# Global maxima of a quantised feed-forward stage: one matmul with a repeated column as stationary in place of a transpose, a row maximum and a spreading matmul

## The chip, the cores and the metric

One core of one Trainium2 chip runs the whole program. The metric is the device time of one execution in microseconds (us); the time of a kernel is the median of its runs. Engine names below: PE is TensorE (PEld its weight loads), DVE is VectorE, ACT is ScalarE, POOL is GpSimd, SP is SyncE, whose queue issues the DMAs.

## The reference

A two-layer decoder on 2048 tokens of width 128: causal attention, cross attention, a mixture of experts, latent attention, cross attention, and last a quantised feed-forward. Each is added to its input and normalised. Only the last is touched by the change:

```python
def act_qdq(x):                       # ACT_BITS = 16, qmax = 32767
    scale = jnp.maximum(jnp.max(jnp.abs(x)) / qmax, 1e-12)
    return jnp.clip(jnp.round(x / scale), -qmax - 1.0, qmax) * scale

x = act_qdq(x)
up = act_qdq(x @ lpbq_dequant(w_up).T)
gate = act_qdq(x @ lpbq_dequant(w_gate).T)
sig = fixed_qdq_u16(jax.nn.sigmoid(gate))
gate = act_qdq(gate * sig)
o = act_qdq(gate * up)
return o @ lpbq_dequant(w_down).T
```

`act_qdq` takes the maximum over the whole tensor. So there are five points, numbered k = 0 to 4 here (x, gate, up, gate times sigmoid, gate times up), at which nothing can be quantised before the largest magnitude of all 128 partitions is known on every partition.

## The kernel before

The kernel is one function per stage, run one after the other: `causal_then_cross`, `experts`, `latent_then_cross`, `quantised`. Each engine has its own instruction stream, in the order in which the code writes it, and waits on semaphores. The last stage is `quantised` (from line 1333).

In `quantised`, tokens are cut in four chunks of 512 (NC = 4), and the inner width of 384 in three rows of 128 (NJ = 3). The state lies transposed: G (gate) and U (up) are 128 x 4 x 3 x 512, so one chunk is a tile of 128x1536, and S holds the sigmoid. Bank 7 of PSUM, `psM`, is for the maxima.

One point k goes like this. DVE takes the largest magnitude of each piece into a column of `q_parts` (`absmax`, line 1354). `scale` (lines 1483 to 1500) reduces those to one column `q_col` (128x1, line 1485). PE turns it into a row on partition 0 (`turn_max`, line 1379). DVE takes the maximum of that row, `q_one` (1x1, line 1489). PE spreads it to all partitions with a row of ones as stationary (`spread_max`, line 1384). DVE makes from it the step `q_s` and the factor `q_k`: two instructions for k = 0 (lines 1494, 1495), four linked ones for the others (lines 1497 to 1500; `link` makes DVE wait for the instruction just issued). The last of them is a tensor_tensor with the two SBUF inputs `q_t` and `unit`. It signals `scaled`, on which ACT starts the shift of the tensor by `q_k` (line 1422), which rounds it. DVE then takes the rounding constant off again (lines 1508, 1518, 1555, 1574). ACT also copies the gate and up products out of PSUM (line 1427) and makes the sigmoid (line 1431), which DVE turns to integers in two passes (lines 1512, 1513).

The order around the five points is written out by hand:
- k = 0: ahead of `turn_max(0)` PE has 16 transposes of X and 9 of the weights; ACT copies the turned weights out (line 1443) before it waits for `scaled`.
- k = 1: `turn_max(1)` and `spread_max(1)` lie in the stream of 24 gate and up products (line 1402), behind product 13 and 14; ACT copies 16 products before it waits for `scaled`.
- k = 2: between `q_col` and `q_one` DVE does `sigmoid_integers(2)`. POOL multiplies chunks 0, 1 and 2 of gate and sigmoid (line 1370); DVE takes their absmax, and does `sigmoid_integers(3)` after the first, then the product of chunk 3 itself (line 1541).
- k = 3: between `q_col` and `q_one` DVE does `up_integers(0)`, and between `q_one` and the four instructions `up_integers(1)`. In front of it stands one instruction for the unit (line 1549).
- k = 4: nothing is put between. In front of it stands the unit (line 1566). Then come the shift, the integers, 96 PE passes of the down product (line 1415), and sum, statistics and output by chunk.

Of the kernel before, what the change touches and what calls it, by code (L numbers as in the profile page):

```python
# [981 lines left out]
class Chain:  # L982
# [5 lines left out]
    def link(self, op):  # L988
        op.then_inc(self.sem, 1)
        self.n += 1  # L990
        self.eng.wait_ge(self.sem, self.n)
# [341 lines left out]
def quantised(nc, m, w, prefix):  # L1333
    with ExitStack() as ctx:
        s = m.stages.semaphores(prefix,
                       "step wT_psum wT_ready xT_psum col_psum col_ready row_ready all_psum scaled x_shifted x_ready gu_psum gu_copied"
                       " g_shifted g_int pool_int pool_product sig_ready sig_int product own_product u_shifted u_int q_shifted o_shifted"
                       " last_shifted o_ready o_last y_psum sum_done var_ready ln_done rstd_ready offset_ready act_x_new dve_x_new")
        def sb(name, shape, dt=F32):
# [34 lines left out]

        @block.tensor
        def _(pe):
            def turn_max(k):
                pe.wait_ge(s["col_ready"], k + 1)
                nc.tensor.transpose(psM[0:1, 0:P], m.q_col[:, 0:1], m.ident).then_inc(s["col_psum"], 1)  # L1379

            def spread_max(k):

                pe.wait_ge(s["row_ready"], k + 1)
                nc.tensor.matmul(psM[:, P:P + 1], m.ones_row[0:1, :], m.q_one[0:1, 0:1], start=True,  # L1384
                                 stop=True).then_inc(s["all_psum"], 1)

            for c in range(NC):
                for t in range(CT):
                    mm = nc.tensor.transpose(m.bank[c][:, t * P:(t + 1) * P], m.X[:, CT * c + t, :], m.ident)  # L1389
                mm.then_inc(s["xT_psum"], 1)  # L1390
            for n in range(3 * NJ):
                mm = nc.tensor.transpose(m.bank[4 + n // 3][:, n % 3 * P:(n % 3 + 1) * P], m.qw[:, 4 * n:4 * n + 4, :], m.ident)
            mm.then_inc(s["wT_psum"], 1)
            turn_max(0)
            spread_max(0)
            for n in range(2 * NP):
                which, j, c = n // NP, n % NP // NC, n % NC
                if n < NC:
                    pe.wait_ge(s["x_ready"], n + 1)
                    pe.wait_ge(s["wT_ready"], 3)  # L1400
                wait(pe, s["gu_copied"], n - 2)
                nc.tensor.matmul(m.bank[4 + n % 3][:, :], (w.gate, w.up)[which][:, j, :], m.xq[:, c, :], start=True,  # L1402
                                 stop=True).then_inc(s["gu_psum"], 1)
                if n == NP + 1:
                    turn_max(1)
                if n == NP + 2:
                    spread_max(1)
            for k in range(2, 5):
                turn_max(k)
                spread_max(k)  # L1410
            for c in range(NC):
                pe.wait_ge(s["o_ready"] if c < NC - 1 else s["o_last"], c + 1 if c < NC - 1 else 1)
                for t in range(CT):
                    for j in range(NJ):
                        mm = nc.tensor.matmul(m.bank[c][:, t * D:(t + 1) * D], m.G[:, c, j, t * P:(t + 1) * P], w.down[:, j, :],  # L1415
                                              start=(j == 0), stop=(j == NJ - 1))
                mm.then_inc(s["y_psum"], 1)
# [61 lines left out]
        def _(dve):  # L1479
# [3 lines left out]
            def scale(k, parts, unit, meanwhile=()):  # L1483

                v.tensor_reduce(m.q_col[:, 0:1], parts, AX.X, ALU.max).then_inc(s["col_ready"], 1)  # L1485
                for step in meanwhile[0:1]:
                    step()
                dve.wait_ge(s["col_psum"], k + 1)
                v.tensor_reduce(m.q_one[0:1, 0:1], psM[0:1, 0:P], AX.X, ALU.max).then_inc(s["row_ready"], 1)
                for step in meanwhile[1:]:  # L1490
                    step()
                dve.wait_ge(s["all_psum"], k + 1)
                if unit is None:
                    link(v.tensor_scalar(m.q_s[:, k:k + 1], psM[:, P:P + 1], 1.0 / QMAX, 1e-12, ALU.mult, ALU.max))
                    v.reciprocal(m.q_k[:, k:k + 1], m.q_s[:, k:k + 1]).then_inc(s["scaled"], 1)
                else:
                    link(v.tensor_scalar(m.q_t[:, 0:1], psM[:, P:P + 1], unit, 1.0 / QMAX, ALU.mult, ALU.mult))
                    link(v.tensor_scalar(m.q_s[:, k:k + 1], m.q_t[:, 0:1], 1e-12, None, ALU.max))
                    link(v.reciprocal(m.q_t[:, 0:1], m.q_s[:, k:k + 1]))
                    v.tensor_tensor(m.q_k[:, k:k + 1], m.q_t[:, 0:1], unit, ALU.mult).then_inc(s["scaled"], 1)  # L1500

            def piece_max(n):
                dve.wait_ge(s["gu_copied"], n + 1)
# [15 lines left out]

            link(absmax(v, m.q_parts[:, 0:1], m.X[:, :, :]))  # L1520
            scale(0, m.q_parts[:, 0:1], None)
            for c in range(NC):
                dve.wait_ge(s["x_shifted"], c + 1)
                v.tensor_scalar(m.xq[:, c, :], m.xq[:, c, :], MAGIC, None, ALU.subtract).then_inc(s["x_ready"], 1)
            for n in range(NP):
                op = piece_max(n)
            link(op)
            scale(1, m.q_parts[:, 0:NP], m.q_s[:, 0:1])
            for c in range(NC):
                gate_integers(c)  # L1530
                for n in range(NP + NJ * c, NP + NJ * (c + 1)):
# [2 lines left out]
                    link(op)  # L1534
                if c >= 2:
                    sigmoid_integers(c - 2)
            scale(2, m.q_parts[:, NP:2 * NP], m.q_s[:, 0:1], [lambda: sigmoid_integers(2)])
            for c in range(NC):
                if c >= POOL_PRODUCTS:
                    dve.wait_ge(s["sig_int"], c + 1)  # L1540
# [5 lines left out]
                    dve.wait_ge(s["product"], c + 1)  # L1546
                op = absmax(v, m.q_parts[:, c:c + 1], m.G[:, c, :, :])
            link(op)
            link(v.tensor_scalar(m.q_u[:, 0:1], m.q_s[:, 1:2], 1.0 / SIG, None, ALU.mult))
            scale(3, m.q_parts[:, 0:NC], m.q_u[:, 0:1], [lambda: up_integers(0), lambda: up_integers(1)])  # L1550
            for n, c in enumerate(ORDER):
                dve.wait_ge(s["q_shifted"], n + 1)
                if n < 2:
# [9 lines left out]
                dve.wait_ge(s["pool_product"], n + 1)  # L1563
                op = absmax(v, m.q_parts[:, c:c + 1], m.G[:, c, :, :])
            link(op)
            link(v.tensor_tensor(m.q_u[:, 1:2], m.q_s[:, 3:4], m.q_s[:, 2:3], ALU.mult))
            scale(4, m.q_parts[:, 0:NC], m.q_u[:, 1:2])
            last = m.G[:, NC - 1, :, :]
            dve.wait_ge(s["scaled"], 5)

# [65 lines left out]
def decoder(nc, x, ctxT, mask, head, mid, body, row64, out):  # L1636
    with ExitStack() as ctx:
        m = Names()

        def sb(name, shape, dt=F32):  # L1640
            return ctx.enter_context(nc.sbuf_tensor(name, shape, dt))
# [68 lines left out]
        m.meanvar16, m.offset16 = sb("meanvar16", [P, NC, CT, 2]), sb("offset16", [P, NC, CT])  # L1710
        m.lnvar16, m.rstd16 = sb("lnvar16", [P, NC, CT]), sb("rstd16", [P, NC, CT])
        m.magic = sb("magic", [P, 1])
        m.q_col, m.q_one, m.q_t, m.q_u = sb("q_col", [P, 1]), sb("q_one", [1, 1]), sb("q_t", [P, 1]), sb("q_u", [P, 2])
        m.q_s, m.q_k, m.q_parts = sb("q_s", [P, 5]), sb("q_k", [P, 5]), sb("q_parts", [P, 2 * NJ * NC])
        m.qw = sb("qw", [P, 9 * 4, 32])
        m.qwT = sb("qwT", [P, 9, D])
# [196 lines left out]
```

## Time and profile before

| | before |
|---|---|
| median of 3 runs | 655.23 us (653.45 to 656.75) |
| span of the profiled execution (the only time of its own that the page gives) | 652.6 us |
| busy PE / PEld | 533.4 us (82%) / 428.8 us (66%) |
| busy DVE / ACT / POOL | 438.5 us (67%) / 336.7 us (52%) / 226.7 us (35%) |
| last stage, `quantised` | from 541.6 us to the end |

The span goes from the first to the last instruction; the median of the runs is 2.6 us above it. Busy shares are means over six stages with different limits; for the change only the stretch from 541.6 us on counts.

### The profile page before, as it was taken

The page shows a single profiled execution, that of the slowest core. Times are in us where ns is not written, and L with a number is a line of the kernel's source. Part 1 is how long each engine was busy: PE and PEld are TensorE (multiplying, and loading weights), DVE is VectorE, ACT ScalarE, POOL GpSimd, SP SyncE. Part 2 cuts the span into 40 slices and gives each one's busy share as a digit, 9 for nine tenths or more (in the row PEclk, how much of TensorE's full clock was granted, in tenths as well). Part 3 has the DMA queues.
Part 4 walks back from the last instruction along what each step waited for, and adds up shares of the span by engine and source line. Part 5 has one row for each costly group of instructions (what it writes and reads, how often), then busy time and mean ns, then how long its engine had stood idle before and what let it go on. Part 6 is the DMA issues. An engine that isn't in the chain of part 4 may idle for free. (4 is left out here: it accounts for less than half of the span.)

```text
span 652.6 us, 16200 instructions
## 1 busy us (share of the span) xinstructions
PE 533.4 (82%) x5523; PEld 428.8 (66%) x5530; DVE 438.5 (67%) x1090; ACT 336.7 (52%) x808; POOL 226.7 (35%) x254
## 2 busy tenths in 40 slices
PE   4899988999999785999799999969999987900025
PEld 3777766888887563666588888858888864300025
DVE  2677774677777469445555565557888865689886
ACT  3888882555555431333244544525556555763334
POOL 2666653343442113555400000025544520042400
PEclk9999995999999599899979999979999998965559
DMA  4610000000000000000000000000000000000002
GB/s 135 203 61 12 12 9 12 27 21 21 20 16 2 2 0 2 1 1 1 0 15 15 13 8 21 1 13 26 23 20 24 12 2 1 1 1 0 0 0 64
DMA packets 17853, 13.30 MB, mean 20 GB/s; under 512 B 1617, under 2 KB 17041, under 8 KB 17810
## 3 DMA queue, kind: packets, MB, share of 16 engines
q1 hardware_dynamic: 17810, 12.74, 6.5%
q8 instruction: 25, 0.41, 0.3%
q14 instruction: 18, 0.15, 0.1%
HBM read 8.01 MB, written 1.05 MB: 14 GB/s over the span
## 5 line engine op out<-in xcount | busy, mean ns | idle before, releaser
L341 PE MATMUL bank<-a_mov,a_stat 128*128 128x256 f32 x256 | 68.1, 390 | 0.0
L1197 POOL TENSOR_TENSOR e_hid<-e_gated,e_relu 128x512 f32<-128x512 f32 x32 | 40.6, 1268 | 54.0 <-DVE e_gated L1312 53.9
L520 DVE TENSOR_REDUCE rowmax<-bank 128x8 f32<-128x512 f32 x64 | 44.0, 687 | 16.6 <-PE bank L341 16.6
L341 PEld LDWEIGHTS bank<-a_mov,a_stat 128*128 128x128 f32 x256 | 50.7, 198 | 6.1
L1073 PEld LDWEIGHTS bank<-body_sb,e_hid 128*128 128x128 f32 x288 | 37.6, 195 | 21.5 <-issue 12.9
L139 POOL TENSOR_TENSOR xb<-X,made_bias 128x128 f32<-128x128 f32 x32 | 14.5, 454 | 99.9 <-DVE r L149 89.2
L1174 ACT ACTIVATE e_relu<-bank 128x512 f32<-128x512 f32 x36 | 21.5, 597 | 53.2 <-PE bank L1051 44.1
L434 ACT ACTIVATE vals<-bank 64x128 f32<-64x128 f32 x96 | 26.3, 274 | 42.0 <-PE bank L377 25.5
L254 POOL TENSOR_TENSOR a_stat<-qk,head_sb 128x512 f32<-128x512 f32 x32 | 33.3, 1040 | 37.9 <-ACT qk L424 36.6
L1312 DVE TENSOR_TENSOR e_gated<-e_relu,bank 128x512 f32<-128x512 f32 x32 | 22.0, 686 | 33.6 <-PE bank L1061 21.4
L1073 PE MATMUL bank<-body_sb,e_hid 128*128 128x128 f32 x288 | 39.1, 281 | 2.4 <-DVE r L1284 1.8
L1379 PE MATMUL bank<-head_sb,q_col 128*1 128x128 f32 x5 | 1.7, 332 | 45.9 <-DVE q_col L1485 45.9
L1051 PE MATMUL bank<-e_xTc,body_sb 128*128 128x512 f32 x72 | 37.8, 607 | 1.3 <-DVE e_gated L1312 1.0
L671 PE MATMUL bank<-f,l_score 128*128 128x128 f32 x256 | 36.3, 291 | 0.5 <-ACT f L748 0.5
L510 DVE TENSOR_SCALAR a_soft<-bank 128x512 f32<-128x512 f32 x32 | 22.0, 688 | 21.3 <-PE bank L341 21.3
L341 PE MATMUL bank<-l_mov,l_stat 128*128 128x256 f32 x128 | 36.0, 406 | 0.0
L179 DVE TENSOR_SCALAR X<-r,meanvar,rstd 128x128 f32 (+1 forms) x64 | 22.4, 351 | 17.7 <-ACT rstd L173 17.7
L671 PEld LDWEIGHTS bank<-f,l_score 128*128 128x128 f32 x256 | 32.6, 200 | 1.8 <-ACT f L748 0.8
L254 POOL TENSOR_TENSOR a_mov<-qk,head_sb 128x512 f32<-128x512 f32 x32 | 33.3, 1040 | 0.0
L244 POOL TENSOR_TENSOR qk<-a_rope 128x256 f32<-128x256 f32 x16 | 11.6, 725 | 59.5 <-DVE a_rope L562 30.9
L1379 PEld LDWEIGHTS bank<-head_sb,q_col 128*1 128x1 f32 x5 | 0.4, 80 | 47.6 <-DVE q_col L1485 47.6
L1422 ACT ACTIVATE q_G<-q_G,magic,q_k 128x1536 f32<-128x1536 f32 x11 | 17.8, 1658 | 25.2 <-DVE q_k L1500 25.2
(259 smaller groups left out, 1498.3 us busy)
## 6 DMA issues: line engine op xcount, KB each, us to landing
xs<-X SPq DMA_DIRECT2D x56, 64.0 KB, 1.8
body_sb<-in_body SPq DMA_DIRECT2D x3, 954.0 KB, 5.1
kvT<-in_ctxT SPq DMA_DIRECT2D x32, 64.0 KB, 1.9
out<-X SPq DMA_DIRECT2D x4, 256.0 KB, 2.3
body_sb<-in_body SPq DMA_DIRECT2D x1, 953.5 KB, 5.1
X<-in_x SPq DMA_DIRECT2D x1, 896.0 KB, 6.3
mid_sb<-in_mid SPq DMA_DIRECT2D x1, 448.0 KB, 3.6
head_sb<-in_head SPq DMA_DIRECT2D x1, 424.0 KB, 3.2
```

Of the source, the lines that this page charges most:

```text
L179: self.nc.vector.tensor_scalar(m.X[:, t, :], m.r[:, :], m.meanvar[:, 0:1], m.rstd[:, 0:1], ALU.subtract, ALU.mult).then_inc(self.s["x_new" ...
L254: nc.gpsimd.tensor_tensor(out[:, par, :, :, :], m.qk[:, par, which, :].rearrange("p (b k) -> p b k", b=SB).unsqueeze(2).broadcast_to([P, S ...
L341: mm = nc.tensor.matmul(out[:, 256 * half:256 * half + 256], m.stat[:, par, b, 2 * half:2 * half + 2, :], m.mov[:, par, b, :, :], start=no ...
L434: op = nc.scalar.activation(m.vals[half, par, :, :, a, :, 0:HD].rearrange("p b i c d -> p (b i) c d"), psXV[half, 256:384].rearrange("p (b ...
L510: nc.vector.tensor_scalar(m.soft[:, b, :], psC[par][b][:, :], 40.0, None, ALU.min).then_inc(s[f"clamped{b}"].sem, 1)
L520: nc.vector.tensor_reduce(m.rowmax[:, b, :], psS[b][:, :].rearrange("p (x k) -> p x k", k=T), AX.X, ALU.max).then_inc(s[f"max_done{b}"].se ...
L671: mm = nc.tensor.matmul(psG[half][:, h * P:(h + 1) * P], w.score[:, 4 * half + h, :], m.f[:, par, :], start=True, stop=True)
L1051: nc.tensor.matmul(psZ[n % 2][:, :], w1, m.xTc[:, c, :], start=True, stop=True).then_inc(s["z_psum"], 1)
L1073: mm = nc.tensor.matmul(psY[:, t * D:(t + 1) * D], m.hid[:, n % DEEP, t * P:(t + 1) * P], w2, start=(j == 0 and t == 0), stop=(j == MM - 1 ...
L1174: nc.scalar.activation(m.relu[:, n % DEEP, :], psZ[n % 2][:, :], ACT.Relu).then_inc(s["relu_ready"], 1)
L1197: nc.gpsimd.tensor_tensor(m.hid[:, n % DEEP, :], a, m.relu[:, n % DEEP, :], ALU.mult).then_inc(s["hid_ready"], 1)
L1312: v.tensor_tensor(m.gated[:, g % 2, :], m.relu[:, n % DEEP, :], psW[g % 2][:, :], ALU.mult).then_inc(s["gated"], 1)
```

## The change

The three steps transpose, maximum on partition 0 and spread become two. PE does one matmul with `q_col` repeated 128 times as the stationary operand and the identity as the moving one: row j of the result, on every partition, holds the 128 maxima. DVE then takes the maximum of 128 columns on all 128 partitions. For k = 1 the matmul takes the place of `turn_max` behind product 13, and `spread_max` behind product 14 is gone.

For k = 1 to 4 the four instructions after it become two up to `q_k` (reciprocal, then tensor_scalar with QMAX and the column `most`), and `q_s` comes behind the signal. What depends on the step of the tensors before (`per_step` and `most`) is worked out by `unit_of`, two tensor_scalars that stand after the signal of the point before: after k = 0 for both k = 1 and 2, after k = 2 for k = 3, after k = 3 for k = 4. The instructions of lines 1549 and 1566 go. For k = 2 `sigmoid_integers(2)` stands where it stood. For k = 3 only `up_integers(0)` stays ahead of the signal; `up_integers(1)` comes after it, behind `q_s` and `unit_of`.

```diff
@@ block.tensor
-            def turn_max(k):
+            def spread_maxima(k):
                 pe.wait_ge(s["col_ready"], k + 1)
-                nc.tensor.transpose(psM[0:1, 0:P], m.q_col[:, 0:1], m.ident).then_inc(s["col_psum"], 1)
-            def spread_max(k):
-                pe.wait_ge(s["row_ready"], k + 1)
-                nc.tensor.matmul(psM[:, P:P + 1], m.ones_row[0:1, :], m.q_one[0:1, 0:1], start=True,
+                nc.tensor.matmul(psM[:, 0:P], m.q_col[:, 0:1].broadcast_to([P, P]), m.ident, start=True,
                                  stop=True).then_inc(s["all_psum"], 1)
...
                 if n == NP + 1:
-                    turn_max(1)
-                if n == NP + 2:
-                    spread_max(1)
+                    spread_maxima(1)
             for k in range(2, 5):
-                turn_max(k)
-                spread_max(k)
+                spread_maxima(k)
@@ block.vector
                 v.tensor_reduce(m.q_col[:, 0:1], parts, AX.X, ALU.max).then_inc(s["col_ready"], 1)
-                for step in meanwhile[0:1]:
-                    step()
-                dve.wait_ge(s["col_psum"], k + 1)
-                v.tensor_reduce(m.q_one[0:1, 0:1], psM[0:1, 0:P], AX.X, ALU.max).then_inc(s["row_ready"], 1)
-                for step in meanwhile[1:]:
+                for step in meanwhile:
                     step()
                 dve.wait_ge(s["all_psum"], k + 1)
+                link(v.tensor_reduce(m.q_t[:, 0:1], psM[:, 0:P], AX.X, ALU.max))
                 if unit is None:
-                    link(v.tensor_scalar(m.q_s[:, k:k + 1], psM[:, P:P + 1], 1.0 / QMAX, 1e-12, ALU.mult, ALU.max))
+                    link(v.tensor_scalar(m.q_s[:, k:k + 1], m.q_t[:, 0:1], 1.0 / QMAX, 1e-12, ALU.mult, ALU.max))
                     v.reciprocal(m.q_k[:, k:k + 1], m.q_s[:, k:k + 1]).then_inc(s["scaled"], 1)
                 else:
-                    link(v.tensor_scalar(m.q_t[:, 0:1], psM[:, P:P + 1], unit, 1.0 / QMAX, ALU.mult, ALU.mult))
-                    link(v.tensor_scalar(m.q_s[:, k:k + 1], m.q_t[:, 0:1], 1e-12, None, ALU.max))
-                    link(v.reciprocal(m.q_t[:, 0:1], m.q_s[:, k:k + 1]))
-                    v.tensor_tensor(m.q_k[:, k:k + 1], m.q_t[:, 0:1], unit, ALU.mult).then_inc(s["scaled"], 1)
+                    per_step, most = m.q_u[:, unit, 0:1], m.q_u[:, unit, 1:2]
+                    link(v.reciprocal(m.q_r[:, 0:1], m.q_t[:, 0:1]))
+                    v.tensor_scalar(m.q_k[:, k:k + 1], m.q_r[:, 0:1], QMAX, most, ALU.mult, ALU.min).then_inc(s["scaled"], 1)
+                    link(v.tensor_scalar(m.q_s[:, k:k + 1], m.q_t[:, 0:1], per_step, 1e-12, ALU.mult, ALU.max))
+            def unit_of(n, step, factor):
+                v.tensor_scalar(m.q_u[:, n, 0:1], step, factor, 1.0 / QMAX, ALU.mult, ALU.mult)
+                link(v.tensor_scalar(m.q_u[:, n, 1:2], step, factor, 1e12, ALU.mult, ALU.mult))
...
             scale(0, m.q_parts[:, 0:1], None)
+            unit_of(0, m.q_s[:, 0:1], 1.0)
...
-            scale(1, m.q_parts[:, 0:NP], m.q_s[:, 0:1])
+            scale(1, m.q_parts[:, 0:NP], 0)
...
-            scale(2, m.q_parts[:, NP:2 * NP], m.q_s[:, 0:1], [lambda: sigmoid_integers(2)])
+            scale(2, m.q_parts[:, NP:2 * NP], 0, [lambda: sigmoid_integers(2)])
+            unit_of(1, m.q_s[:, 1:2], 1.0 / SIG)
...
-            link(v.tensor_scalar(m.q_u[:, 0:1], m.q_s[:, 1:2], 1.0 / SIG, None, ALU.mult))
-            scale(3, m.q_parts[:, 0:NC], m.q_u[:, 0:1], [lambda: up_integers(0), lambda: up_integers(1)])
+            scale(3, m.q_parts[:, 0:NC], 1, [lambda: up_integers(0)])
+            unit_of(2, m.q_s[:, 3:4], m.q_s[:, 2:3])
+            up_integers(1)
...
-            link(v.tensor_tensor(m.q_u[:, 1:2], m.q_s[:, 3:4], m.q_s[:, 2:3], ALU.mult))
-            scale(4, m.q_parts[:, 0:NC], m.q_u[:, 1:2])
+            scale(4, m.q_parts[:, 0:NC], 2)
```

## Rows read from the trace of the kernel before

**Rows 1.** The page, part 4: the chain that ended last, by line
```profile
DVE q_parts L1354 2%; PE bank L1402 2%; PE bank L1415 2%; ACT q_G L1422 1%; DVE q_S L1513 1%; DVE q_G L1559 1%; DVE q_S L1512 1%; DVE q_U L1518 1%; PE bank L1389 1%; ACT q_U L1427 0%; DVE q_k L1500 0%; DVE q_G L1541 0%; ACT q_S L1431 0%; PE bank L1384 0%; DVE q_G L1508 0%
```

**Rows 2.** Timeline around k = 0: start us, us, engine line operation
```profile
545.92 0.27 PE L1379 MATMUL bank<-head_sb,q_col 128*1 128x128 f32 x1
546.12 1.25 ACT L1443 ACTIVATE qwT<-bank 128x384 f32<-128x384 f32 x3 [5.15 <-PE bank L1392]
...
547.18 0.17 DVE L1495 RECIPROCAL q_k<-q_s 128x1 f32<-128x1 f32 x1
```

**Rows 3.** Timeline of ACT around k = 1
```profile
560.13 0.60 ACT L1427 ACTIVATE q_U<-bank 128x512 f32<-128x512 f32 x1 [0.26 <-PE bank L1402]
...
560.99 0.60 ACT L1427 ACTIVATE q_U<-bank 128x512 f32<-128x512 f32 x1 [0.26 <-PE bank L1402]
...
562.01 0.60 ACT L1427 ACTIVATE q_U<-bank 128x512 f32<-128x512 f32 x1 [0.42 <-PE bank L1402]
...
563.37 0.60 ACT L1427 ACTIVATE q_U<-bank 128x512 f32<-128x512 f32 x1 [0.77 <-PE bank L1402]
```

**Rows 4.** Timeline around k = 2, DVE, POOL and ACT
```profile
584.23 4.07 POOL L1370 TENSOR_TENSOR q_G<-q_S,q_G 128x1536 f32<-128x1536 f32 x1 [1.96 <-DVE q_S L1513]
585.06 4.05 DVE L1513 TENSOR_SCALAR q_S<-q_S 128x1536 f32<-128x1536 f32 x1
589.04 0.27 DVE L1489 TENSOR_REDUCE q_one<-bank 1x1 f32<-1x128 f32 x1
589.26 3.42 POOL L1370 TENSOR_TENSOR q_G<-q_S,q_G 128x1536 f32<-128x1536 f32 x1 [0.96 <-DVE q_S L1513]
...
590.24 0.15 DVE L1498 TENSOR_SCALAR q_s<-q_t 128x1 f32<-128x1 f32 x1
...
590.62 2.07 DVE L1500 TENSOR_TENSOR q_k<-q_t,q_s 128x1 f32<-128x1 f32 x1
592.61 1.74 DVE L1354 TENSOR_REDUCE q_parts<-q_G 128x1 f32<-128x1536 f32 x1
592.72 6.34 ACT L1422 ACTIVATE q_U<-q_U,magic,q_k 128x1536 f32<-128x1536 f32 x4 [11.37 <-DVE q_k L1500]
...
595.25 0.96 DVE L1513 TENSOR_SCALAR q_S<-q_S 128x1536 f32<-128x1536 f32 x1
```

**Rows 5.** Timeline around k = 3
```profile
603.02 0.15 DVE L1549 TENSOR_SCALAR q_u<-q_s 128x1 f32<-128x1 f32 x1
...
603.28 0.95 DVE L1518 TENSOR_SCALAR q_U<-q_U 128x1536 f32<-128x1536 f32 x1
...
604.15 0.27 DVE L1489 TENSOR_REDUCE q_one<-bank 1x1 f32<-1x128 f32 x1
...
606.03 6.34 ACT L1422 ACTIVATE q_G<-q_G,magic,q_k 128x1536 f32<-128x1536 f32 x4 [6.96 <-DVE q_k L1500]
607.73 0.96 DVE L1555 TENSOR_SCALAR q_G<-q_G 128x1536 f32<-128x1536 f32 x1 [1.73 <-ACT q_G L1422]
```

**Rows 6.** A pair of PE passes by itself, at half clock, before the stage
```profile
538.62 0.80 PE L397 MATMUL bank<-body_sb,oT 128*128 128x128 f32 x2 [0.37 <-ACT oT L486]
```

**Rows 7.** Timeline around k = 4
```profile
628.02 0.16 DVE L1566 TENSOR_TENSOR q_u<-q_s 128x1 f32<-128x1 f32 x1
...
629.17 0.58 PE L1384 MATMUL bank<-q_one,ones_row 1*128 1x1 f32 x2 [0.37 <-DVE q_one L1489]
...
630.63 4.79 ACT L1422 ACTIVATE q_G<-q_G,magic,q_k 128x1536 f32<-128x1536 f32 x3 [18.26 <-DVE q_k L1500]
```

**Rows 8.** Windows: length, busy us (instructions) by engine, PEclk (granted clock), DMA share, GB/s
```profile
603.00:606.10 3.10, 0.96 (x3) 0.58 (x3) 2.83 (x9) 0.07 (x1) 0.00 (x0) 0.50 0.00 0
...
634.50:637.00 2.50, 2.50 (x14) 2.50 (x13) 1.90 (x3) 2.20 (x2) 0.00 (x0) 0.52 0.00 0
...
640.00:646.00 6.00, 6.00 (x54) 5.82 (x53) 4.56 (x24) 3.83 (x11) 0.00 (x0) 1.00 0.15 44
```

**Rows 9.** Groups of instructions, weight loads: line, operation, count, busy us, mean ns
```profile
L1402 PEld LDWEIGHTS bank<-q_xq,qwT 128*128 128x128 f32 x48 | 8.6, 189 | 17.1 <-ACT q_U L1427 7.3 <-issue 6.9 <-DVE q_xq L1524 2.7
```

More of the change, by code:

```diff
@@ L1335, in quantised @@
         s = m.stages.semaphores(prefix,
-                       "step wT_psum wT_ready xT_psum col_psum col_ready row_ready all_psum scaled x_shifted x_ready gu_psum gu_copied"
+                       "step wT_psum wT_ready xT_psum col_ready all_psum scaled x_shifted x_ready gu_psum gu_copied"
                        " g_shifted g_int pool_int pool_product sig_ready sig_int product own_product u_shifted u_int q_shifted o_shifted"
@@ L1393, in _ @@
             mm.then_inc(s["wT_psum"], 1)
-            turn_max(0)
-            spread_max(0)
+            spread_maxima(0)
             for n in range(2 * NP):
@@ L1712, in decoder @@
         m.magic = sb("magic", [P, 1])
-        m.q_col, m.q_one, m.q_t, m.q_u = sb("q_col", [P, 1]), sb("q_one", [1, 1]), sb("q_t", [P, 1]), sb("q_u", [P, 2])
+        m.q_col, m.q_t, m.q_r, m.q_u = sb("q_col", [P, 1]), sb("q_t", [P, 1]), sb("q_r", [P, 1]), sb("q_u", [P, 3, 2])
         m.q_s, m.q_k, m.q_parts = sb("q_s", [P, 5]), sb("q_k", [P, 5]), sb("q_parts", [P, 2 * NJ * NC])
```

## The prediction

> **What bounds the kernel now.** I read four views, in this order. First the page's chain that ended last, by line: within the last stage it runs through DVE, ACT and PE lines of `quantised`, no line over 2% of the span, with small shares for the maxima steps themselves (L1384 and L1500 are in it) [rows 1]. So no engine bounds the stage; a chain of dependent steps does, and a step counts by its length and not by its engine's busy share. The other five stages end before 541.6 us, and the diff does not touch them: I cost them at nothing. Second, the timeline around each of the five maxima, since the question at each is what ACT's shift waited for: the end of `q_k`, or something else [rows 2 to 5, 7]. Third, the windows, for the granted clock that the new matmul will meet: 0.50 of full speed (1.2 GHz) at k = 3, with PE almost idle there, and 1.00 (2.4 GHz) only late in the down product [rows 8]. Last, a pair of PE passes that stands alone, as a price for the new matmul [rows 6]. The page gives no time of the profiled execution beyond its span, 652.6 us; the median of the runs, 655.23 us, lies 2.6 us above it. I take what the steps save off the median unchanged.
>
> **The new step, priced once.** The matmul is a fp32 one with 128 stationary and 128 moving columns: two weight loads and two passes. A pair of this shape, alone and at 1.2 GHz, took 0.80 us [rows 6]; the old second pair with one moving column took 0.58 [rows 7]. The reduce of 128 PSUM columns took 0.27 on one partition [rows 4, 5]. On all partitions I take 0.28, as DVE's lanes run side by side in every 128-partition row here. Reciprocal 0.17 [rows 2], one-element tensor_scalar 0.15 [rows 4], and 0.03 for each hand-over by a linked wait; 0.05 for one between engines. So where nothing hides the path, the way from the start of the `q_col` reduce to ACT's shift is 0.16 + 0.05 + 0.80 + 0.06 + 0.28 + 0.03 + 0.17 + 0.03 + 0.15 + 0.03 = 1.76 us at half clock.
>
> **k = 0: nothing.** ACT is busy with the turned weights until 546.12 + 1.25 = 547.37; `q_k` was ready at 547.18 + 0.17 = 547.35 [rows 2]. The new matmul starts where the transpose did, at 545.92. With 0.5 for the pair at full clock, 0.28, 0.15 + 0.17 and hand-overs it ends at about 547.1. ACT hides the gain, and also up to 0.27 us of loss.
>
> **k = 1: 0.3 us.** Here ACT is not waiting for `q_k` but for products: its copies start 0.86 apart (560.13 to 560.99), then 1.02 and 1.36 apart [rows 3]. That is 0.16 + 0.50 = 0.66 us lost to the two old steps in PE's stream. The new pair costs PE between 0.22 (two passes at 6.0/54 = 0.11 each in a full stream [rows 8]) and 0.5 (the pair alone, a little over half of its 0.80 [rows 6]). The column has only just arrived, so its first weight load (0.19 [rows 9]) is exposed: I take 0.36 and a gain of 0.3, bounds 0.15 to 0.45. `q_k` comes at about 562.0, well before the 16th copy ends at 563.97 [rows 3], so the moved `q_s` and `unit_of` are hidden there. PE does wait at its new place for `q_col`, with products 14 to 17 queued behind, but the transpose waited in the same place.
>
> **k = 2: 1.8 us, set by POOL.** This is the largest term. `q_col` was ready 5 us before `sigmoid_integers(2)` ended, so PE's part is fully hidden, whatever the pair costs. That pass itself took 4.05 us for 0.96 of work: it ended at 589.11, so it started at 588.15, which is 0.15 before POOL's recorded end at 588.30. The `q_k` tensor_tensor did the same: one element, 2.07 us, ended at 592.69, with POOL's product on until 592.68 [rows 4]. Both show DVE held until POOL's product is over, and that the true release is 0.15 before its recorded end, here 592.53. The one-element tensor_scalar of L1498, 0.15 us at 590.24, ran inside the same product without being held [rows 4]. The new `q_k` is such a tensor_scalar with another pointer operand. So the reduce starts at 589.04 as before, and 0.27 + 0.03 + 0.17 + 0.03 + 0.15 + 0.03 later, at 589.72, ACT starts: 3.0 us earlier than 592.72. ACT's earlier start is slack, as DVE sets what follows. DVE adds `q_s` and two `unit_of` instructions, 0.5 us with the hand-overs, and starts the first absmax (1.74) at 590.2, done at 591.95. The next instruction, L1512 on 1536 elements, wants what the product holds and waits until 592.53. Before, L1512 began at 592.61 + 1.74 = 594.35. The gain on DVE is 1.8 and not 3.0, and the POOL product is late next. The gap of 0.6 us in front of it covers the added instructions; without that cover they would cost 0.5. From there to 603.0 DVE goes without a gap, and shifts as a block.
>
> The Trainium skill, SBUF — State Buffer, section Who interferes with whom, says that a DVE instruction with two SBUF inputs blocks against a GpSimd instruction that reads SBUF. By that rule, the trace agrees: the 2.07 us row goes and the gain stands.
>
> **k = 3: 1.25 us.** Before, from the unit instruction at 603.02 to ACT at 606.03: 3.01 us [rows 5]. After: no unit instruction, and one `up_integers` ahead of the signal. It begins 0.07 after the column reduce and leaves DVE free 0.87 later (603.28 to 604.15 [rows 5]), at 0.94; the PE pair is there at 0.16 + 0.05 + 0.80 + 0.06 = 1.07. PE is late by 0.13 and sets the path, which is then the 1.76 above. 3.01 - 1.76 = 1.25, bounds 1.0 to 1.4. The moved work (`q_s` 0.15, `unit_of` 0.35, `up_integers(1)` 0.95) takes 1.45 while DVE waits for the first shift anyway: 607.73 - 606.03 = 1.70 [rows 5]. That cover is thin, 0.25 us. From ACT's start to 628.0 the pattern of ACT, DVE and POOL hangs on that start alone, and moves as a block.
>
> **k = 4: 0.85 us.** From 628.02 to 630.63 is 2.61 us [rows 7]; the new way is 1.76, all of it exposed. Bounds: with a pair as short as the old 0.58, 1.07; with one of 1.0, 0.65. The late `q_s` delays DVE's own shift of the last chunk by 0.2, beside three ACT shifts of 4.79 us. The down product and the tail are unchanged.
>
> **Sum.** 0 + 0.3 + 1.8 + 1.25 + 0.85 = 4.2 us. 655.2 - 4.2 = 651.0 us (0.64%); terms at their bounds give 3.6 to 4.8.
>
> **Rivals.**
> (a) *The new `q_k` is held by POOL like the old one.* Then at k = 2 `q_k` ends at 592.68 as before, and `q_s` and `unit_of` follow: 0.5 us lost in place of 1.8 gained, 4.2 - 2.3 = 1.9, so 653.3 us. For it: wide tensor_scalars are held (L1513), and the old factor was. Against it: L1498, same shape, was not [rows 4]. I give it 0.10.
> The Trainium skill, Vector Engine (DVE) Microarchitecture Reference, section 5.1, gives tensor_scalar the mode with two ports when source and destination lie in SBUF and their outermost dimension is even, or odd and equal; read for one element, that is this rival. By that rule the trace disagrees as far as L1498 goes, 0.15 us.
> (b) *Slower: the weight load from one repeated column is slow.* Each of the two loads would be longer by L than the 0.19 of a normal one [rows 9]. No row shows such a load. Exposed are six (k = 1, 3, 4), and the two of k = 0 beyond 0.27 us; k = 2 has 5 us of cover. The gain is gone at 8L - 0.27 = 4.2, L = 0.56 us, three times a normal load more. At L = 1 the kernel would take 655.2 - 4.2 + 7.7 = 658.7 us. A repeated address asks for less memory, not more: 0.03. No excluding reason for a gain either, so small L below nothing lies in the range.
> (c) *PE's clock rises at another point of the down product.* In the cold part a pass takes 2.5/14 = 0.179 us, in the warm one 0.111 [rows 8]; the cold part lasted from 633.3 to about 637, some 20 passes. The stage reaches its end with PE as idle before as now, but at another moment. Without the cold part it gains 20 x 0.068 = 1.4 us more (649.6), and with twice as much it loses 1.4 (652.4). 0.06 each.
> (d) *The change does less than it says*, since the start of a later block depends on something that these rows do not show: 653 to 655, 0.05.
>
> **How the numbers follow.** Forecast 651.0, chance 0.70, own range 650.0 to 652.0; (a) 0.10, (b) 0.03, (c) 0.12, (d) 0.05. The range of 8 in 10 takes in the bounds of the terms, (c), most of (a), and the spread of the runs, 653.45 to 656.75: 649.0 to 653.7. A measurement of this kernel can tell about 0.5% (3.3 us) from no change, and the forecast is only 0.9 us beyond that, so even within it some 0.15 falls in the band. Faster by over 0.5%: 0.55 of the forecast, 0.06 and 0.02 of (c): 0.63. Within: 0.15 + 0.10 + 0.04 + 0.04 = 0.33. Slower: 0.04, (b) and a remnant.
>
> **What would show it.** k = 2: the `q_k` row lasts 0.15 and not 2 us, ACT starts the U shift about 0.6 us after `sigmoid_integers(2)`, and the next L1512 is stretched, about 1.3 to 1.5 us long, ending 0.8 after POOL's product. k = 3 and 4: 1.76 us from `q_col` to ACT, with the PE pair at 0.80. k = 1: the copies' distances add up to 0.36 over 0.86 each. k = 0: ACT's shift directly after its copies. I would be wrong with a stretched small DVE instruction at k = 2, a pair well over 0.8 us, or a shift after which another engine turns out to be late.

## The result, and the profile after

| | before | changed |
|---|---|---|
| median (range) of 20 runs each | 654.5 us (653.05 to 659.85) | 650.69 us (649.23 to 657.43) |
| ratio, 95% interval | | 0.9941 [0.9927, 0.9954] |
| span of the profiled execution | 652.6 us | 648.9 us (that execution took 650.72 us) |
| busy PE / DVE / ACT / POOL | 533.4 / 438.5 / 336.7 / 226.7 us | 531.8 / 437.4 / 336.7 / 226.7 us |

The changed kernel is 3.8 us faster; the interval of the ratio stands for 3.0 to 4.8 us. Nearly all busy times stayed where they were: what went is waiting. The timeline of the changed kernel at k = 2 answers to [rows 4] (start us, us, engine line operation):

```profile
582.92 0.80 PE L1380 MATMUL bank<-head_sb,q_col 128*128 128x128 f32 x2 [8.50 <-DVE q_col L1477]
...
583.76 4.05 DVE L1507 TENSOR_SCALAR q_S<-q_S 128x1536 f32<-128x1536 f32 x1
587.74 0.28 DVE L1481 TENSOR_REDUCE q_t<-bank 128x1 f32<-128x128 f32 x1
587.96 3.44 POOL L1370 TENSOR_TENSOR q_G<-q_S,q_G 128x1536 f32<-128x1536 f32 x1 [0.96 <-DVE q_S L1507]
588.05 0.17 DVE L1487 RECIPROCAL q_r<-q_t 128x1 f32<-128x1 f32 x1
588.25 0.21 DVE L1488 TENSOR_SCALAR q_k<-q_r,q_u 128x1 f32<-128x1 f32 x1
588.38 0.20 DVE L1489 TENSOR_SCALAR q_s<-q_t,q_u 128x1 f32<-128x1 f32 x1
588.50 6.34 ACT L1414 ACTIVATE q_U<-q_U,magic,q_k 128x1536 f32<-128x1536 f32 x4 [8.44 <-DVE q_k L1488]
...
588.87 1.75 DVE L1354 TENSOR_REDUCE q_parts<-q_G 128x1 f32<-128x1536 f32 x1
590.54 1.68 DVE L1506 TENSOR_SCALAR q_S<-q_S 128x1536 f32<-128x1536 f32 x1
592.25 0.96 DVE L1507 TENSOR_SCALAR q_S<-q_S 128x1536 f32<-128x1536 f32 x1
```

The factor `q_k` takes 0.21 us inside POOL's product, where it took 2.07. The next wide instruction, L1506, is now the one that waits: 1.68 us for 0.95 of work, ending 0.82 after POOL's recorded end (591.40), as L1513 had done before. k = 3 answers to [rows 5]:

```profile
600.02 0.16 DVE L1477 TENSOR_REDUCE q_col<-q_parts 128x1 f32<-128x4 f32 x1
600.10 0.95 DVE L1512 TENSOR_SCALAR q_U<-q_U 128x1536 f32<-128x1536 f32 x1
600.24 0.50 PEld L1380 LDWEIGHTS bank<-head_sb,q_col 128*128 128x128 f32 x2 [16.82 <-DVE q_col L1477]
600.24 0.80 PE L1380 MATMUL bank<-head_sb,q_col 128*128 128x128 f32 x2 [16.52 <-DVE q_col L1477]
601.07 0.29 DVE L1481 TENSOR_REDUCE q_t<-bank 128x1 f32<-128x128 f32 x1
...
601.85 6.34 ACT L1414 ACTIVATE q_G<-q_G,magic,q_k 128x1536 f32<-128x1536 f32 x4 [7.00 <-DVE q_k L1488]
...
602.34 0.96 DVE L1512 TENSOR_SCALAR q_U<-q_U 128x1536 f32<-128x1536 f32 x1
603.55 0.96 DVE L1552 TENSOR_SCALAR q_G<-q_G 128x1536 f32<-128x1536 f32 x1 [0.25 <-ACT q_G L1414]
```

The PE pair took the 0.80 us of [rows 6]. DVE idles only 0.25 us before the first subtraction of the loop, against 1.73 in [rows 5]: the moved pass fills that wait. At k = 1 (ACT) and k = 4, for [rows 3] and [rows 7]:

```profile
559.98 0.60 ACT L1419 ACTIVATE q_U<-bank 128x512 f32<-128x512 f32 x1 [0.26 <-PE bank L1397]
...
561.22 0.60 ACT L1419 ACTIVATE q_U<-bank 128x512 f32<-128x512 f32 x1 [0.64 <-PE bank L1397]
...
562.08 0.60 ACT L1419 ACTIVATE q_U<-bank 128x512 f32<-128x512 f32 x1 [0.26 <-PE bank L1397]
...
623.84 0.16 DVE L1477 TENSOR_REDUCE q_col<-q_parts 128x1 f32<-128x4 f32 x1
...
624.05 0.79 PE L1380 MATMUL bank<-head_sb,q_col 128*128 128x128 f32 x2 [23.02 <-DVE q_col L1477]
624.88 0.29 DVE L1481 TENSOR_REDUCE q_t<-bank 128x1 f32<-128x128 f32 x1 [0.89 <-PE bank L1380]
...
625.65 4.79 ACT L1414 ACTIVATE q_G<-q_G,magic,q_k 128x1536 f32<-128x1536 f32 x3 [17.46 <-DVE q_k L1488]
```

One distance between copies is 1.24 (559.98 to 561.22) and the next is 0.86 again: 0.38 us lost in place of 0.66.

To compare whole stretches I took distances between marks in the timelines; each mark is the start of the instruction named. "Again" and "third" are the same two kernels, profiled once more in the experiments.

| us | before | before again | changed | changed again | changed third |
|---|---|---|---|---|---|
| start of the stage (first PE transpose) | 541.68 | 537.46 | 539.06 | 540.61 | 540.63 |
| ACT's first copy of turned weights to first product, k = 0 | 2.54 | 2.54 | 2.51 | 2.51 | 2.51 |
| first product to ACT's shift, k = 1 | 15.20 | 16.70 | 16.42 | 14.90 | 14.91 |
| from there to `q_col`, k = 2 | 20.13 | 20.13 | 20.14 | 20.14 | 20.13 |
| `q_col` k = 2 to `q_col` k = 3 | 19.21 | 19.21 | 17.31 | 17.31 | 17.32 |
| `q_col` k = 3 to ACT's shift | 2.82 | 2.82 | 1.83 | 1.82 | 1.81 |
| shift to `q_col` k = 4 | 22.19 | 22.19 | 21.99 | 21.99 | 22.01 |
| `q_col` k = 4 to ACT's shift | 2.41 | 2.41 | 1.81 | 1.81 | 1.82 |
| down product, first pass to start of last sum | 12.71 | 13.70 | 13.97 | 12.96 | 12.94 |

The fifth to the eighth line, from `q_col` of k = 2 to ACT's shift at k = 4, add up to 46.63 us before and 42.94 after: 3.69 us, the same in every profile to a few hundredths. With 0.28 at k = 1 (15.20 against 14.91 at the higher clock, 16.70 against 16.42 with the later rise) and 0.04 at k = 0 (2.544 against 2.506), the steps give 4.0 us, and the medians 3.8.

The spans of the first two profiles differ by 3.7 us too, but not for that reason. 2.6 of it came before the stage, in code that is the same. In the stage the steps gave 4.0. Of these 2.8 were taken back where PE's clock rose late, 16.42 - 14.91 = 1.5 in the gate products and 13.97 - 12.71 = 1.3 in the down product, and 0.1 in the transposes that open the stage. The windows of the changed kernel show the clock (columns as in [rows 8]; 0.50 is the level of 1.2 GHz, 1.00 that of 2.4 GHz, and a value between them is a window with a change of level in it):

```profile
546.10:549.50 3.40, 3.35 (x5) 1.53 (x6) 1.89 (x4) 2.06 (x4) 0.00 (x0) 0.54 0.00 0
549.50:555.00 5.50, 5.50 (x14) 2.45 (x13) 3.90 (x7) 3.75 (x7) 0.00 (x0) 1.00 0.00 0
...
628.36:633.80 5.44, 5.44 (x25) 5.44 (x26) 2.79 (x3) 3.36 (x3) 0.00 (x0) 0.50 0.00 0
633.80:636.90 3.10, 3.10 (x27) 3.10 (x26) 2.00 (x9) 0.50 (x2) 0.00 (x0) 0.88 0.00 0
```

A single pair of profiles would thus have given nearly the right difference by two errors that cancel. Whether the late rise belongs to the change had to be tested.

### The profile page after: what moved, and what is told of

It is laid out like the page before. It is cut to its first block and busy times, and to the rows that moved or that the text cites. A ratio compares the mean times of both kernels' runs of the same rounds, so it can differ in the third digit from the quotient of the medians.

```text
span 648.9 us, 16195 instructions
## 1 busy us (share of the span) xinstructions
PE 531.8 (82%) x5518; PEld 427.3 (66%) x5525; DVE 437.4 (67%) x1090; ACT 336.7 (52%) x808; POOL 226.7 (35%) x254
## 5 line engine op out<-in xcount | busy, mean ns | idle before, releaser
L1380 PE MATMUL bank<-head_sb,q_col 128*128 128x128 f32 x10 | 3.3, 421 | 48.0 <-DVE q_col L1477 48.0
L1380 PEld LDWEIGHTS bank<-head_sb,q_col 128*128 128x128 f32 x10 | 2.1, 262 | 50.8 <-DVE q_col L1477 50.8
```

## The experiments

Theory: the gain is three separate things, a held instruction at k = 2, a shorter chain at each maximum, and one pass behind the signal at k = 3; the single matmul itself is a small part. Rivals: the matmul is what counts; DVE's own work and not POOL's product sets the end at k = 2; the change delays PE's clock. Line numbers below are those of each kernel, which differ by a few. Where a step is quoted, it is a distance of the table above.

**e1, one instruction of the kernel before.**

```diff
-                    v.tensor_tensor(m.q_k[:, k:k + 1], m.q_t[:, 0:1], unit, ALU.mult).then_inc(s["scaled"], 1)
+                    v.tensor_scalar(m.q_k[:, k:k + 1], m.q_t[:, 0:1], unit, None, ALU.mult).then_inc(s["scaled"], 1)
```

> The kernel before with one instruction exchanged: the factor q_k of k = 1 to 4 comes from a tensor_scalar with the unit as pointer scalar, not from a tensor_tensor with two SBUF inputs. Theory (POOL's product holds the tensor_tensor, not the tensor_scalar): at k = 2 the row lasts 0.15 to 0.21 us in place of 2.07, ACT's shift of U starts 1.9 us earlier, the next L1512 is stretched to about 1.0 to 1.1, and DVE reaches k = 3 about 1.8 us earlier; nothing changes at k = 1, 3, 4. Kernel: 1.8 us faster, ratio 0.997. Rival (any small DVE instruction in this place is held, or the hold costs nothing since something else is late): the row keeps its 2 us or the start of k = 3 does not move, ratio 1.000.

652.66 us, before beside it 654.07; ratio 0.9974 [0.9955, 0.9993]. The timeline of DVE at k = 2:

```profile
589.27 0.21 DVE L1500 TENSOR_SCALAR q_k<-q_t,q_s 128x1 f32<-128x1 f32 x1
589.40 1.74 DVE L1354 TENSOR_REDUCE q_parts<-q_G 128x1 f32<-128x1536 f32 x1
591.06 1.09 DVE L1512 TENSOR_SCALAR q_S<-q_S 128x1536 f32<-128x1536 f32 x1
```

The row lasts 0.21 us and L1512 is stretched to 1.09, both as expected. `q_col` to `q_col` is 17.49 us, 1.72 less than before. At k = 3 and 4 the pointer form costs 0.05 more each (0.21 for 0.16). I had expected no change there. So 1.6 of the 4.0 us come from one exchanged instruction. The median moved by 1.4 us, within its interval. In this place the small DVE instruction is held or not by its form.

**e2, the one matmul alone.** The kernel before with the matmul and the reduce on all partitions; the four instructions, the unit instructions and both `up_integers` ahead of the signal stay.

```diff
-                nc.tensor.transpose(psM[0:1, 0:P], m.q_col[:, 0:1], m.ident).then_inc(s["col_psum"], 1)
...
-                nc.tensor.matmul(psM[:, P:P + 1], m.ones_row[0:1, :], m.q_one[0:1, 0:1], start=True,
+                nc.tensor.matmul(psM[:, 0:P], m.q_col[:, 0:1].broadcast_to([P, P]), m.ident, start=True,
                                  stop=True).then_inc(s["all_psum"], 1)
...
+                link(v.tensor_reduce(m.q_all[:, 0:1], psM[:, 0:P], AX.X, ALU.max))
...
-                    link(v.tensor_scalar(m.q_t[:, 0:1], psM[:, P:P + 1], unit, 1.0 / QMAX, ALU.mult, ALU.mult))
+                    link(v.tensor_scalar(m.q_t[:, 0:1], m.q_all[:, 0:1], unit, 1.0 / QMAX, ALU.mult, ALU.mult))
```

> The kernel before with the one matmul and the reduce on all partitions alone; the four instructions up to q_k, their place, the two unit instructions and both up_integers ahead of the signal stay as they were, and the first of the four reads the reduced column. Theory: k = 0 gains 0, k = 1 gains 0.3, k = 2 gains 0 (the tensor_tensor is held to the same end of POOL's product), k = 3 loses about 0.1 (one more instruction, PE was hidden before), k = 4 gains about 0.25. Sum 0.4 us, ratio 0.999 to 1.000, not to be told from no change. Rival (the single matmul is what made the kernel faster): 2 us or more of gain, ratio 0.997 or less.

653.42 us, ratio 0.9987 [0.9967, 1.0007]: not to be told from no change. By the steps: 0.11 gained at k = 0, 0.22 at k = 1, nothing at k = 2, 0.13 lost at k = 3, 0.21 gained at k = 4, together 0.4 us, as expected, though I had given k = 0 nothing. At k = 2 the timeline of DVE shows why an earlier arrival brings nothing:

```profile
588.70 2.71 DVE L1488 TENSOR_TENSOR q_k<-q_t,q_s 128x1 f32<-128x1 f32 x1
591.33 1.74 DVE L1354 TENSOR_REDUCE q_parts<-q_G 128x1 f32<-128x1536 f32 x1
```

The tensor_tensor is issued 0.6 us sooner and is held 0.6 us longer. The rival that the matmul makes the gain falls: it asked for 2 us or more, and the steps give 0.4.

**e3, the shorter chain alone.** The kernel before with its transpose, row maximum and spreading matmul, both `up_integers` ahead of the signal, and the new chain. `unit_of` and its calls, not shown here, are those of the changed kernel.

```diff
-                    link(v.tensor_scalar(m.q_t[:, 0:1], psM[:, P:P + 1], unit, 1.0 / QMAX, ALU.mult, ALU.mult))
-                    link(v.tensor_scalar(m.q_s[:, k:k + 1], m.q_t[:, 0:1], 1e-12, None, ALU.max))
-                    link(v.reciprocal(m.q_t[:, 0:1], m.q_s[:, k:k + 1]))
-                    v.tensor_tensor(m.q_k[:, k:k + 1], m.q_t[:, 0:1], unit, ALU.mult).then_inc(s["scaled"], 1)
...
+                    link(v.reciprocal(m.q_t[:, 0:1], psM[:, P:P + 1]))
+                    v.tensor_scalar(m.q_k[:, k:k + 1], m.q_t[:, 0:1], QMAX, most, ALU.mult, ALU.min).then_inc(s["scaled"], 1)
+                    link(v.tensor_scalar(m.q_s[:, k:k + 1], psM[:, P:P + 1], per_step, 1e-12, ALU.mult, ALU.max))
```

> The kernel before with the two-instruction chain to q_k, q_s and the units behind the signal, and the old transpose, row maximum and spreading matmul kept; both up_integers stay ahead of the signal. Theory: k = 0 and 1 gain 0, k = 2 gains 1.8 (POOL's product is late next), k = 3 and 4 gain 0.5 each (0.19 for the unit instruction, 0.3 for two instructions fewer). Sum 2.8 us, ratio 0.9957. Rival (the matmul is what counts): under 1 us. With the run that has the matmul alone, the rest of the whole change (about 0.8 us) should be the move of one up_integers behind the signal at k = 3.

651.99 us, ratio 0.9963 [0.9938, 0.9988]. By the steps 17.31 + 2.44 + 22.04 + 2.03 = 43.82, 2.8 us less than before, as expected: 1.7 at k = 2 and 0.5 to 0.6 each at k = 3 and 4. At k = 0 it loses 0.07 (2.61 for 2.54) and at k = 1 it gains 0.04.

**e7, the pass at k = 3 put back ahead of the signal**, in the changed kernel.

```diff
-            scale(3, m.q_parts[:, 0:NC], 1, [lambda: up_integers(0)])
+            scale(3, m.q_parts[:, 0:NC], 1, [lambda: up_integers(0), lambda: up_integers(1)])
             unit_of(2, m.q_s[:, 3:4], m.q_s[:, 2:3])
-            up_integers(1)
```

> The changed kernel with both up_integers ahead of the signal at k = 3, as in the kernel before. Theory: from the q_col of k = 3 to ACT's shift it takes 0.87 more for the pass, less 0.13 since the PE pair is then hidden: 1.83 + 0.74 = 2.57 us; the stretch from there to the q_col of k = 4 stays 21.99. Kernel 0.7 us slower than the changed one. Rival (the pass behind the signal delays the first subtraction of the next loop, so that its place does not matter): no difference.

`q_col` to shift takes 2.58 us (expected 2.57), the stretch after it 22.04, so the step is worth 0.8. The median, 651.16 us beside 650.69, does not resolve it. Matmul 0.4, chain 2.8 and this pass 0.8 make 4.0: the parts add up to the whole.

**e5 and e6, small instructions added at k = 2** in the changed kernel, behind `unit_of`: three, and ten.

```diff
             unit_of(1, m.q_s[:, 1:2], 1.0 / SIG)
+            for _ in range(3):
+                link(v.tensor_scalar(m.q_r[:, 0:1], m.q_t[:, 0:1], 1.0, None, ALU.mult))
```

> The changed kernel with three more linked one-element tensor_scalars on DVE after unit_of at k = 2, about 0.2 us each, 0.6 in all. Theory (POOL's product, not DVE, sets when the next wide instruction starts; the changed kernel has about 0.65 us of cover there): the distance from the q_col of k = 2 to that of k = 3 stays 17.31 within 0.05 us, and the stretched L1506 shrinks from 1.68 to about 1.1. Rival (DVE's own work sets it): the distance grows by 0.6 us.

> The same with ten instructions in that place, about 1.9 to 2.0 us. Theory: 0.65 us of it is covered by POOL's product, so the distance from the q_col of k = 2 to that of k = 3 grows by 1.25 to 1.35, from 17.31 to about 18.6, and L1506 takes its own 0.95. Rival (DVE's own work sets it): it grows by 1.9 to 2.0.

The DVE timelines, three first:

```profile
589.81 0.53 DVE L1535 TENSOR_SCALAR q_r<-q_t 128x1 f32<-128x1 f32 x3
590.38 1.75 DVE L1354 TENSOR_REDUCE q_parts<-q_G 128x1 f32<-128x1536 f32 x1
592.05 1.12 DVE L1506 TENSOR_SCALAR q_S<-q_S 128x1536 f32<-128x1536 f32 x1
```

```profile
589.36 1.85 DVE L1535 TENSOR_SCALAR q_r<-q_t 128x1 f32<-128x1 f32 x10
591.24 1.75 DVE L1354 TENSOR_REDUCE q_parts<-q_G 128x1 f32<-128x1536 f32 x1
592.91 0.95 DVE L1506 TENSOR_SCALAR q_S<-q_S 128x1536 f32<-128x1536 f32 x1
```

With three, `q_col` to `q_col` stays at 17.32 us and L1506 shrinks from 1.68 to 1.12. With ten it is 18.47: 1.16 more for 1.88 of added time, so 0.72 was covered, the 0.73 by which L1506 was stretched. The growth is just under what I expected, as ten cost a little under 1.9 and the cover was 0.72 and not 0.65. The medians, 650.99 and 650.78 us (ratios 0.994 each, intervals 0.9915 to 0.9965 and 0.9915 to 0.9964), are too wide to show 1.2 us; the reading rests on the distances. POOL's product is what is late next at k = 2, and its cover has a measured size.

**e4, no products of gate and up on POOL**, in the changed kernel. If a product on POOL holds DVE that long, it may cost more than it saves.

The subtraction of the rounding constant, a pass of its own for these two chunks in the changed kernel, is fused into the product.

```diff
-            for n, c in enumerate(ORDER[0:2]):
-                pool.wait_ge(s["pool_int"], n + 1)
-                nc.gpsimd.tensor_tensor(m.G[:, c, :, :], m.G[:, c, :, :], m.U[:, c, :, :], ALU.mult).then_inc(s["pool_product"], 1)
...
             for n, c in enumerate(ORDER):
                 dve.wait_ge(s["q_shifted"], n + 1)
+                dve.wait_ge(s["u_int"], n + 1)
+                link(v.scalar_tensor_tensor(out=m.G[:, c, :, :], in0=m.G[:, c, :, :], scalar=MAGIC, in1=m.U[:, c, :, :],
+                                            op0=ALU.subtract, op1=ALU.mult))
+                op = absmax(v, m.q_parts[:, c:c + 1], m.G[:, c, :, :])
                 if n < 2:
-                    dve.wait_ge(s["u_int"], n + 1)
-                    v.tensor_scalar(m.G[:, c, :, :], m.G[:, c, :, :], MAGIC, None, ALU.subtract).then_inc(s["pool_int"], 1)
                     up_integers(n + 2)
...
```

> The changed kernel, in which DVE does all four products of gate and up itself, with the subtraction of the rounding constant fused in (scalar_tensor_tensor), and POOL does none of these two. Theory: POOL's products hold DVE longer than DVE needs for them. In the profile of before L1555 took 4.20 and L1559 4.96 us, of which 3.25 and 3.2 were waits; two fused products cost 3.5 more, and two subtractions of 0.95 and the absmax order stay or go. From ACT's start at k = 3 to the q_col of k = 4: 1.65 + 4 x 3.5 + 2 x 0.95 = 17.6 in place of 22.0 us, 4.4 us faster than the changed kernel, about 8 faster than before, ratio 0.987 to 0.988. Rival (the products on POOL are overlap worth having): the stretch gets longer by up to 1.6 us, as DVE takes over 3.5 us of work and sheds 1.9.

645.25 us, ratio to before 0.9842 [0.9813, 0.9872]: with e8 the fastest of this study, 5.4 us below the changed kernel by the medians (the interval stands for 1.9 us either way). The changed kernel first, then e4 (timelines of DVE and POOL in that loop):

```profile
604.58 4.08 POOL L1373 TENSOR_TENSOR q_G<-q_G,q_U 128x1536 f32<-128x1536 f32 x1 [13.18 <-DVE q_G L1552]
605.29 4.20 DVE L1552 TENSOR_SCALAR q_G<-q_G 128x1536 f32<-128x1536 f32 x1
609.41 0.95 DVE L1512 TENSOR_SCALAR q_U<-q_U 128x1536 f32<-128x1536 f32 x1
609.57 4.06 POOL L1373 TENSOR_TENSOR q_G<-q_G,q_U 128x1536 f32<-128x1536 f32 x1 [0.90 <-DVE q_G L1552]
610.28 4.96 DVE L1556 SCALAR_TENSOR_TENSOR q_G<-q_G,q_U 128x1536 f32<-128x1536 f32 x1
```

```profile
603.45 1.76 DVE L1548 SCALAR_TENSOR_TENSOR q_G<-q_G,q_U 128x1536 f32<-128x1536 f32 x1 [0.25 <-ACT q_G L1411]
605.24 1.75 DVE L1354 TENSOR_REDUCE q_parts<-q_G 128x1 f32<-128x1536 f32 x1
606.91 0.95 DVE L1509 TENSOR_SCALAR q_U<-q_U 128x1536 f32<-128x1536 f32 x1
607.78 1.75 DVE L1548 SCALAR_TENSOR_TENSOR q_G<-q_G,q_U 128x1536 f32<-128x1536 f32 x1
```

Both instructions that had taken 4.20 and 4.96 us were mostly waits. The waits come to 3.24 and 3.21 us (4.20 less the 0.96 of such a pass, 4.96 less 1.75). The stretch from the shift to `q_col` takes 17.37 us in place of 21.99: 4.6 less, 4.4 expected. Two things are in it: 6.45 us of waits gone for 3.5 us of products, and two subtractions of 0.96 fused away. No run parts them. An estimate from these rows gives about 3 us to the first alone.

**e8, POOL multiplies nothing in this stage.** As e4, with POOL's three products of gate and sigmoid on DVE too.

```diff
-        POOL_PRODUCTS = 3
+        POOL_PRODUCTS = 0
...
                 if c >= POOL_PRODUCTS:
+                    if c == 1:
+                        sigmoid_integers(3)
                     dve.wait_ge(s["sig_int"], c + 1)
```

> The version with both later products on DVE, in which DVE also does the three products of gate and sigmoid that POOL did, so that POOL multiplies nothing in this stage. Theory: in the changed kernel POOL's three products hold DVE for 1.35 + 3.1 + 0.73 = 5.2 us (L1506 2.30 and 1.68 for 0.95, L1507 4.05 for 0.96), and three products cost DVE 3 x 1.75 = 5.25. So nothing is gained or lost: the end of the stretch at k = 3 moves by less than 0.2 us against the version with two products moved. Rival (holding is worse than working, also here): 1 us or more of gain; rival (POOL's overlap is real here): 1 us or more of loss.

645.11 us, ratio 0.984 [0.9801, 0.988], beside 645.25 for e4. From ACT's shift at k = 1 to `q_col` at k = 3 it takes 18.80 + 18.87 = 37.67 us, against 20.14 + 17.31 = 37.45. That is 0.22 lost where under 0.2 was expected: DVE works now for what it waited for before. So the rule isn't that POOL is bad: a product on POOL costs DVE 3.1 to 3.3 us where a wide instruction comes right behind it, and less where absmax (a reduce, 1.75 us at 588.87 inside POOL's product, in the timeline of the changed kernel at k = 2) fills the time.

**e9 to e11, the two kernels unchanged**, for the clock.

> The kernel before, unchanged, looked at once more. Theory (the clock's rise lies at another point in each execution, whatever the kernel): the steps that do not use PE repeat within 0.05 us (ACT's shift at k = 1 to the q_col of k = 2 20.13, q_col of k = 2 to k = 3 19.21, q_col of k = 4 to the shift 2.41), while the start of the stage, the gate products (15.2 us with a warm PE, about 16.7 when it starts at half clock) and the down product (12.4 to 14.0 in the profiles so far) differ from the first profile by up to 1.5 us. Rival (the change itself shifts the clock against it): both lie as in the first profile of before, 15.2 and 12.7.

> The changed kernel, unchanged, looked at once more. Theory: the steps repeat within 0.05 us (17.31 from the q_col of k = 2 to that of k = 3, 1.83 and 1.81 from q_col to the shift at k = 3 and 4), the gate products are either 14.9 or 16.4 and the down product anywhere from 12.4 to 14.0. Rival (the change causes the late rise): 16.4 and 14.0 again.

> The same kernel a third time, with the same expectations: under the theory the three profiles of the changed kernel do not agree in the gate and down products; under the rival they do, at 16.4 and 14.0.

The kernel before gave 653.46 us (0.9992 [0.9979, 1.0004] against itself); the changed kernel 651.19 and 649.7 us (0.9954 [0.9934, 0.9974] and 0.9934 [0.9913, 0.9955]). Their steps repeat to 0.02 us, as the table shows, and the gate products do not: 15.20 and 16.70 in one kernel, 16.42, 14.90 and 14.91 in the other. A window from the first product on, in the kernel before again (nearly all of it at 1.2 GHz), then in the changed kernel again (all at 2.4 GHz):

```profile
544.60:548.00 3.40, 3.40 (x5) 1.59 (x6) 1.95 (x4) 2.08 (x4) 0.00 (x0) 0.55 0.00 0
```

```profile
547.50:550.90 3.40, 3.40 (x8) 1.62 (x9) 2.65 (x5) 3.03 (x6) 0.00 (x0) 1.00 0.00 0
```

Each kernel met both levels, so the late rise of the first pair of profiles does not belong to the change. The down product spread too (12.4 in e6 to 14.0 us), and so did the start of the stage. Of the 13 profiles of this study, 5 had a granted clock of 1.00 in such a window (before, e10, e11, e4, e6) and 8 had 0.53 to 0.57. That is too few to exclude that the change makes one case more frequent. The medians lie 0.2 us from the sum of the steps, but their interval leaves room for 0.8 to 1.0 us either way.

## Why the prediction was right, and where it was off

651.0 us was forecast, within 649.0 to 653.7, and 650.69 measured. The mechanism of each part stood; several sizes and one statement did not. The two ends of the sum were off as well, in opposite senses: it started from the median of three runs, 655.23, where twenty gave 654.5, and it took off 4.2 where the steps gave 4.0. From 654.5 the same sum would have said 650.3. That the forecast lies 0.3 us from the measured time is in part luck.

- **k = 0**, nothing: 0.04. `q_k` was ready 0.35 us before ACT's last copy ended (544.54 against 544.89), and ACT's shift did follow its copies directly. In the kernel before, `q_k` and the last copy ended within 0.02 us of each other, and the earlier `q_k` brings 0.11 (e2: 2.43 for 2.54). The chain and its `unit_of` cost 0.07 of it (e3: 2.61). Why they do is open.
- **k = 1**, 0.3 us: 0.28, and 0.22 of it with the matmul alone (e2). PE's stream lost 0.38 where I took 0.36.
- **k = 2**, 1.8 us: 1.7. The two readings that made this term, that POOL held the tensor_tensor and that the product is late next, are shown by e1, e5 and e6. The term was over-sized by 0.1: I put the old start of L1512 at the absmax's start plus its length, 594.35, and the trace has it at 594.27, as the two overlap by 0.08; 594.27 - 592.53 = 1.74. The stretch of the next L1512 was named too short as well: 1.68 us (L1506), not 1.3 to 1.5; its end, 0.82 behind POOL's, was as forecast. `q_k` itself took 0.21 and not 0.15, as I had priced a tensor_scalar with a pointer operand by one without, though L1497, which has one and reads PSUM, took 0.20 to 0.22 in the kernel before; here that only moved ACT's start, which has slack.
- **k = 3**, 1.25: 1.2 (3.01 - 1.83). PE's pair took 0.80 and ended at 601.04, and the reduce began at 601.07, behind the pass; at k = 2 it began 0.07 ahead of the end of its pass. So PE was late by about 0.1, as forecast, and the missing 0.06 is the pointer operand's, now on the path. The moved pass is worth 0.8 of this term (e7), and left 0.25 us of idle time, just the cover I had named.
- **k = 4**, 0.85: 0.8, again short by the 0.06 of the pointer.
- **Sum**, 4.2: 4.0 by the steps, 3.8 by the medians.

Of the rivals, (a), the held tensor_scalar, fell with the row of 0.21 us. The Trainium skill, SBUF — State Buffer, section Who interferes with whom, has both sides of it: two SBUF inputs block against GpSimd's reads, one input outside the modes with two ports does not, and a reduce never does. By that rule, the traces agree: the two-input `q_k` took 2.07 and 2.71 us, the one-input one 0.21, and absmax its own 1.75. The literal reading, for one element, of the Trainium skill's Vector Engine (DVE) Microarchitecture Reference, section 5.1, is not borne out: no one-element tensor_scalar was held.

Rival (b), slow loads of a repeated column, fell: 0.50 us for the two at half clock, like any other pair. Here the prediction said that no row shows such a load, and that was wrong. The kernel before builds a bias in the experts stage from repeated columns (L1093, L1096 and L1102). They are written with `broadcast_to`, and their shape alone does not tell them apart. The trace of the kernel before has for L1096:

```profile
L1096 PEld LDWEIGHTS bank<-body_sb x16: 287/333/333, 226.6 to 229.7; 128*128 128x128 f32 x16
```

287 to 333 ns at half clock, against up to 333 for the loads of L1384 and 337 for those of L1415: the rival could have been closed before the run.

Rival (c), the clock, was real in both directions but in single executions only. I had it in the down product alone; the gate products have it as well, with 1.5 us between the cases.

The change in short: its name speaks of the matmul, and the matmul gave 0.4 of 4.0 us.

## What to carry to other kernels

A tiny DVE instruction can cost what POOL is doing: look at it by form, and where a one-element tensor_tensor stands beside a POOL product, a pointer scalar does the same work unheld. Count the waits that a POOL product puts on DVE against the time DVE would need itself: here two products took 3.5 us of work off DVE and cost it 6.45 of waiting, and taking them back, with the subtraction fused in, brought more than the whole change. For gains under one per cent, compare distances between marks in several profiles of each kernel; they repeated to 0.02 us where PE's clock was not in them, while the medians carried an interval of 1.8 and two single profiles agreed by accident.

## What the runs showed of the hardware that I had not expected

- A one-element tensor_scalar from SBUF takes 0.15 us with constants and 0.21 with a pointer scalar. `unit_of` shows both: its two instructions took 0.15 and 0.14 at k = 2, where the factors are constants, and 0.21 and 0.20 at k = 3, where one factor is a column (`q_s[:, 2:3]`).
- The stage as such is steady, but PE's granted clock right behind the first product was 1.00 (2.4 GHz) in some executions and 0.55 (1.2 GHz but for the end) in others of the same kernel, and made the stretch of the gate products 14.9 or 16.4 us long in the changed kernel. The unchanged five stages ended between 537.5 and 542.6 us.
- Weight loads from one column repeated 128 times cost what others do: 0.50 us for two at half clock, 0.30 at full.
